# Routing stage: inputs loaded ahead, logits before a projection, clearing moved to GpSimd in the attention

**Trace summary.** How to read it: one execution, slowest core, us unless ns; L and a number is a source line. 1 busy time by engine, 2 the same in 40 slices (tenths; PEclk the granted TensorE clock), 3 DMA queues, 4 the chain that set the end, 5 groups by cost and what they waited for, 6 DMA issues and landing times. The chain is left out here.

```text
span 3565.6 us, 61753 instructions
## 1 busy us (share of the span) xinstructions
PE 3337.2 (94%) x21900; PEld 1995.5 (56%) x21900; DVE 2441.4 (68%) x5488; ACT 1551.6 (44%) x2750; POOL 272.5 (8%) x379
## 2 busy tenths in 40 slices
PE   7978999999999999679959999969999999999999
PEld 4643222222222222568834454438898988898988
DVE  4537989888898985520123444349888888888885
ACT  4533888888888888112211222213222222222221
POOL 0013110101101110110010000000000000000000
PEclk9986999999999999879979999989999999999999
DMA  5678656565565640511121122040000000000000
GB/s 206 258 245 101 85 71 91 72 84 77 79 85 72 88 68 6 186 59 39 36 79 61 61 81 77 31 154 10 12 10 12 10 12 9 13 9 12 10 10 10
DMA packets 144179, 239.89 MB, mean 67 GB/s; under 512 B 22808, under 2 KB 100224, under 8 KB 143488
## 3 DMA queue, kind: packets, MB, share of 16 engines
q1 hardware_dynamic: 134768, 220.67, 29.2%
q0 software_dynamic: 4608, 12.59, 1.1%
q10 hardware_dynamic: 4624, 4.46, 0.4%
HBM read 170.38 MB, written 66.86 MB: 67 GB/s over the span
## 5 line engine op out<-in xcount | busy, mean ns | idle before, releaser
L682 DVE TENSOR_REDUCE at_pmax<-at_psm 128x2 f32<-128x1024 f32 (+1 forms) x832 | 945.3, 1179 | 130.2 <-PE at_psm L513 125.3
L619 ACT ACTIVATE ring<-at_pss 128x512 f32<-128x512 f32 (+1 forms) x1664 | 895.8, 596 | 191.9 <-PE at_pss L537 189.0
L537 PE MATMUL at_pss<-at_qs,at_ks 99*128 99x512 bf16 (+1 forms) x1664 | 511.7, 386 | 12.7 <-ACT ring L619 6.8
L1698 PE MATMUL mt_psd<-mt_xl,mt_key_in 128*128 128x128 f32 x4096 | 491.0, 278 | 2.4 <-DMA mt_key_out<-m_out 2.4
L1698 PEld LDWEIGHTS mt_psd<-mt_xl,mt_key_in 128*128 128x128 f32 x4096 | 469.6, 193 | 3.8 <-DMA mt_key_out<-m_out 2.5
L1724 PE MATMUL mt_psu<-mt_key_out,mt_g 128*128 128x256 f32 x2048 | 447.4, 379 | 1.3 <-DVE mt_g L1934 1.3
L545 PE MATMUL at_pso<-ring,at_vw 128*32 128x512 f32 (+1 forms) x3328 | 443.6, 605 | 0.0
L1724 PEld LDWEIGHTS mt_psu<-mt_key_out,mt_g 128*128 128x128 f32 x2048 | 386.7, 190 | 52.6 <-DVE mt_g L1934 1.4
L537 PEld LDWEIGHTS at_pss<-at_qs,at_ks 99*128 99x128 bf16 (+1 forms) x1664 | 116.4, 98 | 485.5 <-ACT ring L619 425.3
L1786 ACT ACTIVATE mt_g<-mt_psd 128x512 f32<-128x512 f32 x256 | 152.9, 598 | 351.1 <-PE mt_psd L1698 350.7
L511 PE MATMUL at_psm<-at_ks,at_qs 64*128 64x512 bf16 (+1 forms) x1024 | 272.6, 344 | 15.1 <-DVE at_pmax L682 9.9
(11 more groups left out here) (219 smaller groups left out, 3881.4 us busy)
## 6 DMA issues: line engine op xcount, KB each, us to landing
at_ks<-k_dram SPq DMA_DIRECT2D x192, 200.1 KB, 6.8
k_dram<-pj_kp SPq DMA_DIRECT2D x24, 800.5 KB, 5.4
v_dram<-pj_v SPq DMA_DIRECT2D x8, 1664.0 KB, 9.1
at_vd<-v_dram SPq DMA_DIRECT2D x32, 416.0 KB, 10.3
pj_ctx<-ctxT SPq DMA_DIRECT2D x8, 1601.0 KB, 11.7
at_kh<-k_dram SPq DMA_DIRECT2D x128, 100.1 KB, 5.6
aw_ctxT<-ctxT SPq DMA_DIRECT2D x8, 1601.0 KB, 7.2
at_qs<-q_dram SPq DMA_DIRECT2D x192, 64.0 KB, 7.0
```

Source lines behind the costliest of these rows:

```text
L537: nc.tensor.matmul(ps_s[0:r, score_slot(u, n), :], ks[:, g, j, kt * P:kt * P + r], qs[:, g, j, :], start=True, stop=True).then_inc(s_mm, 1)
L619: nc.scalar.activation(pr[0:r, (NST * g + n) % PRING, :], ps_s[0:r, score_slot(u, n), :], ACT.Exp, scale=SCALE).then_inc(expd, 1)
L682: nc.vector.tensor_reduce(heads, found, AX.X, ALU.max).then_inc(m_red, 1)
L1698: ins = nc.tensor.matmul(ps_d[:, j % 2, y * P:y * P + P], key_in[:, k, j * YB + y, :], xl[:, s, k, :], start=k == 0, stop=k == KC - 1)
```

**Starting point.**

| what | us |
|---|---|
| median of 3 runs | 3559.53 |
| lowest to highest | 3559.08 to 3561.53 |
| the profiled execution's own time | 3567.27 |
| its span in the trace | 3565.6 |
| last matmul of the attention ends | 1433.2 |
| stage `route` opens (first load issued) | 1440.59 |
| first load of `experts` issued | 1548.27 |

**Task.**

```python
x = x + tanh(g_xattn[0]) * attention(ctx, ctx, layernorm(x))     # 16 heads, ... @ Wo.T + bo
h = layernorm(x)
logits = einsum('blh,he->ble', h, Wr) + br
top_expert = argmax(logits, axis=-1)                             # one expert of 4 for each token
out = sum_e mask_e * (relu(h @ We1[e] + be1[e]) @ We2[e] + be2[e])
x = x + tanh(g_ffn[0]) * out
... second layer: attention of width 256, then a product-key memory ...
```

**Modification.** Six constants of the routing stage (`wo`, `wr`, `br`, `iota_e`, `base0`, `before`) and the heads of batch 0 are loaded by SyncE in the attention, after its loop over batches. `wo` lies in the buffer of the low-rank weights, the heads of batch 0 in that of the memory's keys; both buffers now live longer. GpSimd clears a buffer in the attention and stores it over all of `xs_dram` (68 blocks of 256 KB) and the three spare blocks of `ys_dram`, three blocks after each unit's split; SyncE's clearing in `route` goes. In `route` DVE copies the constants before the first residual, and PE computes the first logits before the third projection.

```diff
 # attend_heads, SyncE, after the loop over batches
+sp.wait_ge(k_out, len(halves))
+for n, tile in t["route"].items():
+    sp.dma_start(tile.ap(), t[n + "_in"]).then_inc(t["route_in"], 16)
+sp.wait_ge(o_stored, 1 + G * HG * 16)
+sp.dma_start(t["heads0"], t["o_dram"][0].rearrange("(k p) n -> p k n", p=P)).then_inc(t["heads_in"][0], 16)
 for g in range(G):
...
 # attend_heads, GpSimd
+blocks = [t["xs_rows"][n * TOK:(n + 1) * TOK] for n in range(E * REGION // TOK)]
+blocks += [t["ys_dram"][n] for n in range(FULL_BLOCKS, MAX_BLOCKS)]
+PER_UNIT = -(-len(blocks) // (UNITS - 4))
+def clear(n):
+    for block_ in blocks[n * PER_UNIT:(n + 1) * PER_UNIT]:
+        pool.dma_start(block_.rearrange("(k p) d -> p k d", p=P), full["q"][:, :, :]).then_inc(t["zeroed"], 16)
...
 split(1)
+pool.wait_ge(mixed_out, 5)
+nc.gpsimd.memset(full["q"][:, :, :], 0.0).then_inc(biased, 1)
+pool.wait_ge(biased, 2 + NT // QT)
 for i in range(1, UNITS // 2):
     for s in range(2):
         spread(i, s)
         divide(2 * i + s - 2)
         split(2 * i + s)
+        clear(2 * i + s - 2)
 for u in range(UNITS - 2, UNITS):
     divide(u)
+pool.wait_ge(t["zeroed"], 16 * len(blocks))
...
 # route
-wo = sb("wo", [P, KC, D])
...
+wo, wr, br, iota, base0, before_f = (t["route"][n] for n in ("wo", "wr", "br", "iota_e", "base0", "before"))
...
+def heads(b):
+    return t["heads0"] if b == 0 else oT[:, b % NO, :, :]
...
 # route, SyncE
-heads_in(0)
-for dst, name in ((wo, "wo"), (wr, "wr"), (br, "br"), (iota, "iota_e"), (base0, "base0"), (before_f, "before")):
-    sp.dma_start(dst.ap(), t[name + "_in"]).then_inc(w_in, 16)
-for b in range(1, NO):
+for b in range(1, NO + 1):
     heads_in(b)
-sp.wait_ge(counted, 1)
-for n in range(FULL_BLOCKS, MAX_BLOCKS):
-    sp.dma_start(t["ys_dram"][n].rearrange("(k p) d -> p k d", p=P), zeros[:, :, :]).then_inc(tailed, 16)
-for b in range(NO, B):
+for b in range(NO + 1, B):
     sp.wait_ge(projected, b - NO + 1)
     heads_in(b)
...
-sp.wait_ge(counted, 2)
-for e in range(E):
-    n = sp.value_load(st["table"][0:1, 1 + E + e:2 + E + e], min_val=0, max_val=B * S)
-    sp.dma_start(t["xs_dram"][e, bass.ds(n, TOK)].rearrange("(k p) d -> p k d", p=P),
-                 zeros[:, :, :]).then_inc(tailed, 16)
-sp.wait_ge(tailed, 16 * (E + MAX_BLOCKS - FULL_BLOCKS))
 # route, PE
 turn(0)
+logits(0)
 project_heads(2)
-logits(0)
 # route, DVE
+constants()
 residual(0)
 residual(1)
-constants()
 route_rows(0)
 # route, GpSimd
-nc.gpsimd.memset(zeros[:, :, :], 0.0).then_inc(counted, 1)
```

More of the change, by code:

```diff
@@ L779, in route @@
 def route(nc, sem, t, st):
-    NW = 6
     NO, NX = 4, 4
@@ L788, in route @@
         oT = sb("oT", [P, NO, KC, S])
-        wo = sb("wo", [P, KC, D])
-        wr, br, iota = sb("wr", [P, KC, E]), sb("br", [P, E]), sb("iota", [P, E])
-        base0, before_f = sb("base0", [P, E]), sb("before_f", [P, P])
+        wo, wr, br, iota, base0, before_f = (t["route"][n] for n in ("wo", "wr", "br", "iota_e", "base0", "before"))
         before, ones = sb("before", [P, P], BF16), sb("ones", [P, P], BF16)
@@ L798, in route @@
         place, slotf, slot = sb("place", [P, QT, E]), sb("slotf", [P, QT]), sb("slot", [P, NX, QT], U32)
-        base, zeros = sb("base", [P, E]), sb("zeros", [P, TQ, D])
+        base = sb("base", [P, E])
         rows, back = sb("rows", [P, 2, NT]), sb("back", [P, 2, NT])
@@ L804, in route @@
         ps_l, ps_r = ps("psl", [P, 512]), ps("psr", [P, 512])
-        w_in, made, o_in = sem("rt_w"), sem("rt_made"), [sem(f"rt_o{s}") for s in range(NO)]
+        w_in, made, o_in = t["route_in"], sem("rt_made"), t["heads_in"]
         projected, taken = sem("rt_projected"), sem("rt_taken")
@@ L811, in route @@
         scattered = [sem(f"rt_scattered{s}") for s in range(2)]
-        counted, tailed = sem("rt_counted"), sem("rt_tailed")
+        counted = sem("rt_counted")
+        def heads(b):
+            return t["heads0"] if b == 0 else oT[:, b % NO, :, :]
         with nc.Block() as block:
@@ L817, in heads_in @@
                 def heads_in(b):
-                    sp.dma_start(oT[:, b % NO, :, :], t["o_dram"][b].rearrange("(k p) n -> p k n", p=P)).then_inc(o_in[b % NO], 16)
-                heads_in(0)
-                for dst, name in ((wo, "wo"), (wr, "wr"), (br, "br"), (iota, "iota_e"), (base0, "base0"), (before_f, "before")):
-                    sp.dma_start(dst.ap(), t[name + "_in"]).then_inc(w_in, 16)
-                for b in range(1, NO):
+                    sp.dma_start(heads(b), t["o_dram"][b].rearrange("(k p) n -> p k n", p=P)).then_inc(o_in[b % NO], 16)
+                for b in range(1, NO + 1):
                     heads_in(b)
-                sp.wait_ge(counted, 1)
-                for n in range(FULL_BLOCKS, MAX_BLOCKS):
-                    sp.dma_start(t["ys_dram"][n].rearrange("(k p) d -> p k d", p=P), zeros[:, :, :]).then_inc(tailed, 16)
-                for b in range(NO, B):
+                for b in range(NO + 1, B):
                     sp.wait_ge(projected, b - NO + 1)
@@ L854, in project_heads @@
                         for k in range(KC):
-                            ins = nc.tensor.matmul(ps_o[:, b % 2, q, :], oT[:, b % NO, k, q * P:q * P + P], wo[:, k, :],
+                            ins = nc.tensor.matmul(ps_o[:, b % 2, q, :], heads(b)[:, k, q * P:q * P + P], wo[:, k, :],
                                                    start=k == 0, stop=k == KC - 1)
@@ L889, in ranks @@
                     ins.then_inc(ranked, 1)
-                pe.wait_ge(w_in, 16 * NW)
+                pe.wait_ge(w_in, t["route_n"])
                 project_heads(0)
@@ L941, in constants @@
                 def constants():
-                    dve.wait_ge(w_in, 16 * NW)
+                    dve.wait_ge(w_in, t["route_n"])
                     nc.vector.tensor_copy(base[:, :], base0[:, :])
@@ L1985, in build @@
         slots = x_life.enter_context(nc.sbuf_tensor("slots_sb", [P, NT], U32))
+        keys = x_life.enter_context(nc.sbuf_tensor("keys", [P, 2 * MH, NK], F32))
+        low = x_life.enter_context(nc.sbuf_tensor("low", [P, 2, D], F32))
+        route_sb = {n: x_life.enter_context(nc.sbuf_tensor("early_" + n, shape, F32)) for n, shape in
+                    (("wr", [P, KC, E]), ("br", [P, E]), ("iota_e", [P, E]), ("base0", [P, E]), ("before", [P, P]))}
         ring = stage_life.enter_context(nc.sbuf_tensor("ring", [P, 8, S], F32))
         quad = stage_life.enter_context(nc.sbuf_tensor("quad", [P, 4, S], F32))
-        keys = stage_life.enter_context(nc.sbuf_tensor("keys", [P, 2 * MH, NK], F32))
-        low = stage_life.enter_context(nc.sbuf_tensor("low", [P, 2, D], F32))
         xs_dram = nc.dram_tensor("xs_dram", (E, REGION, D), F32, kind="Internal").ap()
@@ L1998, in build @@
             "low": {n: (low[32 * i:32 * i + 16, 0, :], low[32 * i:32 * i + 16, 1, :]) for i, n in enumerate("qkv")},
+            "route": route_sb | {"wo": low}, "route_in": sem("rt_w"), "route_n": 16 * 6,
+            "heads0": keys[:, :, :].rearrange("p a n -> p (a n)").rearrange("p (k n) -> p k n", n=S),
+            "heads_in": [sem(f"rt_o{s}") for s in range(4)], "zeroed": sem("rt_zeroed"),
             "weights_in": sem("weights"), "weights_n": 16 * (4 + 4 + 6),
```

**Estimate beforehand.** The routing stage's head and end were taken to lie bare on the path. Gains of 11.3 us at the head and about 3 at the end, less 1 for a cold TensorE, were given as 13.5 us: 3546 us, range 3540 to 3555.

**Effect.** About level: a run takes 0.22% less time than it did.

| | before | changed |
|---|---|---|
| median, us (15 runs each) | 3561.33 | 3553.22 |
| lowest to highest, us | 3559.08 to 3564.64 | 3550.18 to 3557.56 |
| ratio of the times, 95% interval | | 0.9978, 0.9971 to 0.9984 |
| span of the profiled execution, us | 3565.6 | 3551.0 |
| from the routing stage's opening to the experts' first load, us | 107.68 | 98.04 |

The kernel became 8.1 us faster. The two traces differ by 14.6 us, of which 9.64 us are the routing stage. The other 4.9 us are there before it opens: GpSimd's first split comes 2.0 us earlier, and its first two splits are 41.89 us apart before and 38.08 us in the changed trace, while the attention behind them is 0.96 us longer.

The account below looks back on a forecast made before the run.

Parts of the forecast that it names:

- PE starts earlier, 5.5 us: Routing stage's head: with weights and first heads already in SBUF, PE starts at about 1440.8 instead of 1446.29, saving 5.5 us.
- The first logits ahead of the third projection, 8.3 less 2.5 us: Routing stage's head: DVE's 8.33 us wait for logits vanishes, but DVE meets the later third projection about 2.5 us early.
- 11.3 were forecast: Routing stage's head: net gain of 11.3 us, from 5.5 for PE's start plus 8.3 less 2.5 for the logits.
- The clears at the end, 3 us: Routing stage's end: without the four clears, issued past the last scatter, the experts' first load starts about 3 us earlier.
- 1 us off for a cold TensorE: Routing stage: 1 us subtracted from the forecast gain for a cold TensorE.
- later batches unchanged: Routing stage after its head: later batches are paced by DVE and keep their length, no gain.
- No stall from GpSimd's clears in the attention: Attention: 71 clears of 256 KB use another queue and GpSimd has time, so no stall is expected.
- What I had feared most: Attention: small stores land after 6.9 us behind clears, costing 89 us less the gain, 3635 us; chance of slower 0.09.

**Why the prediction was right, and where its terms were not.**

The prediction said 3546 us, 13.5 us faster, in a range of 3540 to 3555; it was 3553.22 us, 8.1 us faster by the medians of both. The direction and the main mechanism, the earlier start of TensorE (PE), held. Two of its terms were far too large, and its range held the time only near the upper end. Luck helped with that: 1.83 of the stage's 9.64 us come from later batches that the sum had left unchanged. (The sum's rounded terms add up to 13.3, not 13.5 us, which changes nothing.)

**PE starts earlier, 5.5 us: right, and the main cause.** PE's first projection (the first batch's heads times `wo`) starts 0.19 us after the routing stage opens, where it started at 5.70, since the weights and the first heads are in SBUF, the core's own memory, by then. With the loads alone put back into the stage it was 6.39 us longer and the kernel took 3558.12 us, against 3552.5 to 3553.8 us for three other variants beside it. The loads cost the attention nothing that shows: from the second split to the last it is 1044.29 us long with them and 1044.26 without. With the loads early, but both changes of order undone, the stage was 99.57 us long, 8.1 of the 9.64 us that the whole change gains there, and the ratio to the kernel before was 0.9977, the same as with the whole change (0.9978). How large the loads' share of the time is stays uncertain by some us: with the loads put back the kernel was still 5.4 us faster than the kernel before, while its stage was 3.25 us shorter in the trace.

**The first logits ahead of the third projection, 8.3 less 2.5 us: mis-sized.** The head of the stage, up to DVE's residual of the third batch, gave 7.25 us where 11.3 were forecast. From the first residual to the third it became 1.4 us shorter (21.13 to 19.75), where 5.8 were forecast. The step that failed is that DVE's wait of 8.33 us for the logits would vanish and that it would meet the projection only 2.5 us too early. DVE waited 2.95 us for the logits and 4.08 us for the projection, 7.03 us in all. One cause is the order of ScalarE: the copy of the transposed rows that the logits need stands behind the second batch's root, which DVE feeds 2.5 us after the transposes are done. With the copy put ahead of that root the third residual came 1.96 us earlier, counted from the first. The other cause, read off the rows and not isolated by a run, is TensorE's clock. The logits took 3.58 us at a granted clock of 0.50, the level of 1.2 GHz, after PE had been idle for 3.62 us; before the change the same 16 matmuls, right behind a projection, took 1.84 us at 1.00, the level of 2.4 GHz. The projection behind the logits took 5.90 us in place of the 4.5 I had assumed, most of it still at the lower level. The Trainium skill, "TensorE: Matmul & The Clock Gate", section "What's actually happening", has it that an idle engine runs at 1.2 GHz and a busy one at 2.4 GHz; these rows agree.

So of the two changes of order it was not the logits' place that gained. By the traces the loads gave 5.9 us at the head (4.5 to 6.1 over the five traces with early loads, as the first projection took 6.6 to 5.1 us), the earlier copy of the constants by DVE another 5.6 to 5.9 (without it the transposes waited 7.92 us for them), and the logits' new place took 4.5 back: with the third projection ahead of them the third residual came 15.2 us after the first, in place of 19.75. The kernel with that order got little for it in the end, as its later batches ran 3.0 us longer. So the logits' place is worth nothing that can be measured: without it the kernel took 3552.5 us, a ratio to the kernel before of 0.9968 (0.9955 to 0.9980), which overlaps the whole change's.

**The clears at the end, 3 us: mis-sized.** Taking SyncE's clears out of the stage's end gave 0.56 us in the trace, and putting them back cost 0.73 us. I had compared the last issues, 1542.85 for the clears and 1539.73 for GpSimd's scatters. But the stage closes with a barrier for all engines, and GpSimd's drain there, a row of 2.68 us, comes only after its last scatter has landed. Before the change that ended at 1544.3, and SyncE came at 1544.7. The clears had run beside the drain.

**1 us off for a cold TensorE, later batches unchanged: the other way.** No run shows that 1 us. The later batches were 1.83 us shorter (59.18 for 61.01 us), at a mean granted clock of 0.80 for 0.76. DVE was busy for 46.7 us in both, so it doesn't set their length alone, as I had taken it to. Two projections that took 6.68 and 5.72 us before took 5.39 and 5.16 us, 1.85 us less together. Which projections meet the lower clock changes from kernel to kernel: with the changed kernel and its variants these batches took from 58.5 to 62.2 us.

**No stall from GpSimd's clears in the attention: nearly right.** The small stores of SyncE, which PE's next scores wait for, land 2.3 us after issue, as a median, in place of 1.7, and the scores still find them there: a unit takes 34.76 us before and after (not about 36, as I wrote at the start). What I had feared most, that such a store lands late beside the clears, did occur in one unit of the 24, where a store landed after 4.7 us and PE waited 1.75 us for 0.84. That is the 0.9 us which the clears cost the attention; why it is that unit stays open. That it stays so small fits the Trainium skill, "DMA: Bandwidth & Descriptors", section "Queues, rings and completion order": a DMA engine takes turns between the queues that have work, packet by packet, so a small store on one queue needn't wait for the blocks on another to end. The trace agrees: the small stores land 2.3 us after issue, the blocks issued beside them after 3.0.

Summed by the traces: 5.87 us from the loads, 1.38 from both changes of order in the head, 1.83 from faster later batches, 0.56 at the end, less 0.96 in the attention, 8.7 us in all. The interval of the times' ratio says 5.7 to 10.3 us.

**What to carry to other kernels.**

Where a stage opens with idle engines, loading its first operands in the stage before can be worth the whole wait, here 5.5 us; that is read off the idle time before the first instruction. Taking work away from a stage's end is worth only what stands out behind the slowest other engine at the closing barrier, its drain included: here 0.6 us and not 3, which the barrier's own rows showed and the last issues didn't. And before putting one piece of work ahead of another, follow the engine between them, and ask what the piece behind loses: here a copy queued behind an unrelated root held the logits back by 2.0 us, and the projection behind them came later still.

**What I had not expected of the hardware.**

GpSimd's drain at the end of the stage takes 2.67 us, though its scatters have landed when it begins, and it took as long without the clears in the stage as with them (2667 and 2679 ns). The same projection of 16 matmuls took 3.70 us at a granted clock of 1.00 and 6.68 us where it was 0.54 on average, within one stage (of the kernel with the third projection ahead of the logits). And three 256 KB stores from GpSimd's queue, issued in 2.20 us, delay 4 KB stores on SyncE's queue by 0.6 us as a median.
